# Loads of the first stage regrouped over two queues, and the last store of a transformer block cut in two

## The edit

x^T of groups 0 and 1 arrives in one transfer of 512 KB on SyncE's queue, right behind `pa`. The positions, 4 KB, go to ScalarE's queue, where x^T of group 0 was. SyncE no longer waits for `pa`. At the end the last tile is stored in two halves of 64 rows, one issued by SyncE and one by ScalarE.

```diff
         def _(sp):
             sp.dma_start(pa[:, :], pack_a).then_inc(in_pa, 16)
-            sp.dma_start(pos_sb[:, :], pos).then_inc(in_pos, 16)
+            sp.dma_start(xt[:, 0:2], xT[:, 0:2]).then_inc(in_xt[0], 16)
             sp.dma_start(wqkv[:, :, :], w_qkv).then_inc(in_wqkv, 16)
-            sp.wait_ge(in_pa, 16)
-            sp.dma_start(xt[:, 1], xT[:, 1]).then_inc(in_xt[1], 16)
             sp.dma_start(xk[:, 0:2 * CT, :], x_tok[:, 0:2 * CT]).then_inc(in_xk[0], 16)
             sp.dma_start(pb[:, :], pack_b).then_inc(in_pb, 16)
-            sp.dma_start(xt[:, 2:GROUPS], xT[:, 2:GROUPS]).then_inc(in_xt[2], 16)
+            sp.dma_start(xt[:, 2:GROUPS], xT[:, 2:GROUPS]).then_inc(in_xt[1], 16)
...
-            for c in range(CT):
-                t = TILES - CT + c
-                sp.wait_ge(final_ready, t + 1)
-                sp.dma_start(out_v[:, t, :], xk[:, t, :]).then_inc(out_done, 16)
-            sp.wait_ge(out_done, 16 * (GROUPS - 1 + CT))
+            t = TILES - CT
+            sp.wait_ge(final_ready, t + 1)
+            sp.dma_start(out_v[:, t, :], xk[:, t, :]).then_inc(out_done, 16)
+            t = TILES - 1
+            sp.wait_ge(final_ready, t + 1)
+            sp.dma_start(out_v[0:P // 2, t, :], xk[0:P // 2, t, :]).then_inc(out_done, 16)
+            sp.wait_ge(out_done, 16 * (GROUPS + CT))
...
         def _(act):
             act.dma_start(small[:, :], pack_s).then_inc(in_small, 16)
-            act.dma_start(xt[:, 0], xT[:, 0]).then_inc(in_xt[0], 16)
+            act.dma_start(pos_sb[:, :], pos).then_inc(in_pos, 16)
...
             high_hidden(g, CHUNKS - 1)
+            t = TILES - 1
+            act.wait_ge(final_ready, t + 1)
+            act.dma_start(out_v[P // 2:P, t, :], xk[P // 2:P, t, :]).then_inc(out_done, 16)
...
             def modulate_x(g):
                 pool.wait_ge(mod_ready[0], 1)
-                pool.wait_ge(in_xt[min(g, 2)], 16)
+                pool.wait_ge(in_xt[g // 2], 16)
```

More of the change, by code:

```diff
@@ L150, in block_program @@
         in_small, in_pos, in_pa, in_wqkv, in_pb = (sem(n) for n in ("in_small", "in_pos", "in_pa", "in_wqkv", "in_pb"))
-        in_xt = [sem(f"in_xt{n}") for n in range(3)]
+        in_xt = [sem(f"in_xt{n}") for n in range(2)]
         in_xk = [sem(f"in_xk{n}") for n in range(2)]
```

## The program it belongs to

```python
def ada_rms(x, t, w, tw):
    n = x * jax.lax.rsqrt(jnp.mean(jnp.square(x), axis=-1, keepdims=True) + EPS)
    return n * (w * (1.0 + t @ tw.T))[:, None, :]

h = ada_rms(x, time_emb, ln1_w, ln1_tw)
q, k, v = h @ Wq.T, h @ Wk.T, h @ Wv.T          # in heads of 32
q, k = apply_rope(q, pos_ids), apply_rope(k, pos_ids)
attn = softmax(q @ k.T / sqrt(32))              # within a batch of 32 tokens
x = x + (attn @ v) @ Wo.T
h = ada_rms(x, time_emb, ln2_w, ln2_tw)
return x + silu(h @ Wg.T) * (h @ Wu.T) @ Wd.T
```

## Where the time went without the edit

| | before |
|---|---|
| median time, 3 runs | 108.79 us |
| time of the profiled execution | 108.88 us |
| its span | 107.1 us |
| TensorE matmul busy | 102.3 us (96%) |
| VectorE busy | 72.7 us (68%) |
| ScalarE busy | 53.1 us (50%) |
| GpSimd busy | 51.8 us (48%) |
| moved by DMA | 7.66 MB |
| last `finish` on VectorE starts | 104.54 us |
| last store issued on SyncE | 104.99 us |

### Its profile

One profiled execution on the slowest core, in us unless ns is written; L12 is line 12 of the kernel. 1 busy time (PEld: TensorE's weight loads), 2 busy tenths in 40 slices (PEclk: granted clock), 3 DMA queues, 4 the chain that ended last, 5 costly groups with the idle time before them and its releaser, 6 DMA issues.

```text
span 107.1 us, 2359 instructions
## 1 busy us (share of the span) xinstructions
PE 102.3 (96%) x761; PEld 95.4 (89%) x761; DVE 72.7 (68%) x175; ACT 53.1 (50%) x141; POOL 51.8 (48%) x73
## 2 busy tenths in 40 slices
PE   5999789999999999999999999999999999999990
PEld 3876578769999999999999999999999999999990
DVE  1379779895876993698999837899954446556311
ACT  3155859997886246225762452346425524444300
POOL 1027494999999885205257351052523400555500
PEclk9999999999999999999999999999999999999999
DMA  2979999700000000000020000000200000200011
GB/s 61 280 196 317 422 418 421 294 18 0 0 3 0 6 0 0 0 0 6 0 101 0 0 0 9 0 0 0 98 6 0 0 0 0 101 6 0 0 49 49
DMA packets 3419, 7.66 MB, mean 72 GB/s; under 512 B 592, under 2 KB 1616, under 8 KB 3408
## 3 DMA queue, kind: packets, MB, share of 16 engines
q1 hardware_dynamic: 3120, 7.25, 18.4%
q10 hardware_dynamic: 288, 0.27, 1.1%
HBM read 6.47 MB, written 1.05 MB: 70 GB/s over the span
## 4 chain that ended last, share of the span: by engine, by line
PE 88%; DVE 7%; issue 2%; ACT 1%; DVEq 0%
PE ps_gu L412 43%; PE ps_a L375 4%; PE ps_a L283 4%; PE ps_a L285 4%; PE ps_d L283 4%; PE ps_d L284 4%; PE ps_a L284 4%; PE ps_d L285 4%; PE ps_s L385 3%; PE ps_d L292 3%; PE ps_t L385 2%; PE ps_s L342 2%; PE ps_t L301 2%; PE ps_s L348 2%; PE ps_t L394 1%
## 5 line engine op out<-in xcount | busy, mean ns | idle before, releaser
L1066 POOL TENSOR_TENSOR hf_l<-hf,hf_h 128x256 fp32r<-128x256 f32 x32 | 25.2, 790 | 38.7 <-ACT hf_h L951 38.7
L412 PE MATMUL ps_gu<-h_h,wgu_h 128*128 128x256 f32 x128 | 27.1, 293 | 0.0
L412 PE MATMUL ps_gu<-h_l,wgu_h 128*128 128x256 f32 x128 | 25.6, 282 | 0.0
L412 PE MATMUL ps_gu<-h_h,wgu_l 128*128 128x256 f32 x128 | 25.6, 281 | 0.0
L944 ACT ACTIVATE th<-ps_gu 128x256 f32<-128x256 f32 x32 | 12.2, 382 | 22.0 <-PE ps_gu L412 21.7
L412 PEld LDWEIGHTS ps_gu<-h_h,wgu_h 128*128 128x128 f32 x128 | 20.0, 189 | 0.8 <-ACT h_h L922 0.6
L728 DVE SCALAR_TENSOR_TENSOR sg<-th,ps_gu 128x256 f32<-128x256 f32 x32 | 13.3, 416 | 10.8 <-ACT th L944 10.6
L412 PEld LDWEIGHTS ps_gu<-h_h,wgu_l 128*128 128x128 f32 x128 | 19.7, 188 | 0.0
L412 PEld LDWEIGHTS ps_gu<-h_l,wgu_h 128*128 128x128 f32 x128 | 19.6, 188 | 0.0
L951 ACT ACTIVATE hf_h<-hf 128x256 fp32r<-128x256 f32 x32 | 13.2, 412 | 9.5 <-DVE hf L737 9.5
L737 DVE TENSOR_TENSOR hf<-sg,ps_gu 128x256 f32<-128x256 f32 x32 | 13.4, 419 | 0.9
(11 more groups left out here) (151 smaller groups left out, 184.5 us busy)
## 6 DMA issues: line engine op xcount, KB each, us to landing
wgu<-in_w_gu SPq DMA_DIRECT2D x4, 512.0 KB, 9.4
xk<-in_x_tok SPq DMA_DIRECT2D x2, 512.0 KB, 10.2
wd<-in_w_d SPq DMA_DIRECT2D x2, 512.0 KB, 10.8
out_x<-xk SPq DMA_DIRECT2D x3, 256.0 KB, 2.2
pb<-in_pack_b SPq DMA_DIRECT2D x1, 576.0 KB, 7.3
xt<-in_xT SPq DMA_DIRECT2D x1, 512.0 KB, 8.1
wqkv<-in_w_qkv SPq DMA_DIRECT2D x1, 320.0 KB, 4.8
pa<-in_pack_a SPq DMA_DIRECT2D x1, 288.0 KB, 3.0
```

The costliest lines, as they stand in the source:

```text
L412: mm = pe.matmul(ps_gu[:, n % RING, part, :], w[:, m, span(part * KH + k, 1, P)], h[:, k, :], start=(step == 0 and k == 0), stop=(step == ...
L1066: pool.tensor_tensor(hf_l[:, m], hf[:, m], hf_h[:, m].bitcast(F32), ALU.subtract).then_inc(hf_lo, 1)
```

## Expected

The prediction took the kernel, where the change acts, to be bound by its first three loads, then its last store. It summed 108.79 - 0.1 (start) - 0.1 (store) to 108.6 us, between 108.1 and 109.3.

## Measured

Change in run time: +3.3%.

The changed kernel takes 112.66 us, the median of six runs (112.22 to 114.36), against 108.94 for the kernel before over six runs. The ratio is 1.033 with an interval of 1.027 to 1.038: it is slower by 3.3%, or 3.7 us between the medians, where 108.6 us was forecast. Medians are of all runs of a kernel; ratios leave out the runs that lie more than 1.5% above its fastest.

What follows compares the result with a forecast made beforehand.

Steps and rivals of the forecast that it cites:

- a start earlier by 0.1: Start of the kernel: the first loads let it begin 0 to 0.2 us earlier, 0.1 in the middle.
- three arrivals at the start: TensorE's first pack (0.33 us idle), x^T of group 0 (waited for until 5.64), the projection's weights (0.1 us of slack).
- the store's term: End of the kernel: halving the last store on two queues saves 0.1 us, counted of 0.25 for 64 KB.
- The step on the queue's rate: Start: full slices reach about 420 GB/s, 256 KB more costs 0.6 us, the filled empty stretch gives most back.
- The step that nobody is hurt by earlier loads: Start: the other loads are issued earlier and nobody waited for them; no cost was counted.
- the 0.33 that it allowed at most: Start: with x^T of group 0 and the positions out of its way, the first pack lands up to 0.33 us earlier.
- The way to a slower time that the forecast named: Start: 256 KB at 196 GB/s delay the projection's weights 1.3 us, giving 109.9 us; slower by over 1% had chance 0.09.

## Review

### Why the prediction was wrong

The forecast was 108.6 us with a range up to 109.3, a start earlier by 0.1 and an end earlier by 0.1. The kernel took 112.66. Its picture of the bottleneck was right: three arrivals at the start were tight, and a shift of the start passed to the end, since from the first scores to the last store's issue both traces take 94.4 us. The rate of the queue, the wait for the positions, which it left out, and the sign of the store's term were wrong.

**The main cause** is the first stage: all of x^T of group 0, the weights of the first projection and the positions land late at once. The first projection starts at 8.18 us instead of 6.63, and TensorE, idle meanwhile, then gets half its clock. With VectorE and GpSimd getting in each other's way, the first scores come at 13.60 us instead of 10.55: 3.05 of the 3.5 us of span. The wait that ends last in the changed kernel's trace is that for the positions. Behind it VectorE computes `mod`, the factors of the modulation, at 7.37 instead of 5.67, which is 1.7 of the 3.05. From `mod` to the first scores it took 4.9 us before, 6.2 in the changed kernel, and 5.5 in each of two kernels in which the clock stayed full and VectorE and GpSimd met: the one with more dummy matmuls and the one with nothing changed but the positions and x^T of group 0 exchanged between the queues. So the meeting is about 0.6 us and the half clock about 0.8. Positions on time would not have saved these 3.05 us, as x^T and the weights were late as well.

**The step on the queue's rate failed.** The forecast took the third slice of the kernel before (196 GB/s) for a half-empty queue, priced 256 KB more at 420 GB/s, 0.6 us, and had filling the empty stretch give it back: weights at 6.3 to 6.7 us. With the queue full, that slice moved only 273 GB/s at nine tenths DMA share, and the weights landed at 7.4. At 273 GB/s the 256 KB are 0.96 us, about the 1.0 by which the weights were late. The profile of the kernel before had the sign: its DMA engines were busy seven tenths in that slice, and nine in the one before it, for 280 GB/s. By these, an estimate of a full third slice is 250 to 280 GB/s. The rate of 420 comes only later; why is not shown.

**The step that nobody is hurt by earlier loads failed too.** The forecast said that the other loads are issued earlier and nobody waited for them. With nothing changed but the removal of SyncE's wait for the first pack, the weights landed 0.9 us later, the first projection started at 7.45 and the kernel took 110.68 us, 1.1% more. In three traces with the wait and without the merged transfer the weights land 4.7 to 4.8 us after their issue, in the one without the wait 5.7. In the kernel before, the wait kept the later loads out of the weights' way. With x^T merged it did not help: with the wait the weights landed at 8.1 us, in the slowest run of its kernel, and without it at 7.4 to 8.4 in four traces.

**The positions were left out of the sum.** The forecast counted only that they get out of the first pack's way. The pack came 0.12 us earlier, against the 0.33 that it allowed at most, and 0.08 of that also came in another trace with the loads unchanged. Four kilobytes on ScalarE's queue took 5.0 us instead of 2.9, and VectorE takes the angle steps, which wait for the positions, ahead of the modulation that TensorE waits for. That is the program's order, and it stood in the kernel before. With the positions and x^T of group 0 exchanged alone, the kernel took 110.73 us, 1.2% more: the start came 1.14 us later, and VectorE's and GpSimd's work, which had stood one behind the other, now met, for another 0.74. When the other loads waited until the positions had landed, the same transfer took 2.7 us, so the cause is SyncE's large transfers beside it; that they meet at the shared DMA engines is inferred.

**The late arrivals hide each other.** In the changed kernel the weights at 7.4 would allow a start there, and the positions hold it back to 8.18. Putting the positions back alone brought no gain clear of the noise: 112.42 us, 2.2% above the kernel before with an interval of 0.9 to 3.6, and x^T then at 7.37. Each of three parts, the removed wait, the exchanged positions and the halved store, made the kernel before 1.0 to 1.2% slower by itself. That these sum to about the 3.3% of the whole is no proof that they add: in the trace with the halved store alone only 0.5 us came from the store, and most of the rest from positions that landed 1.1 us late with the loads unchanged. The other two may hold as much chance.

**The clock was not in the sum.** TensorE was busy 0.69 of the 2 us before the first projection, and then had a granted clock of 0.54 and 0.61 for 4 us. When 13 dummy matmuls kept the engine busy, the clock stayed full and the first scores came at 12.81 us instead of 13.60, though the first projection started 0.37 later: 0.8 us is what the half clock cost, on top of what VectorE and GpSimd lose beside each other. The clock isn't the main cause: three of the six runs of the changed kernel had a mean granted clock of 0.999 or more and still had spans of 109.8 to 110.4 us.

**The store's term had the wrong sign.** The forecast had 0.1 us saved by starting two halves on two queues. Each half took longer than a whole tile, 2.0 and 2.3 us against 1.7, and in the traces of all five kernels with halves the span ends 2.6 us or more after the issue, in those of the five others 2.1: 0.5 us lost. The slope between 256 and 128 KB (0.5 us) could not be carried on to two transfers at once. The Trainium skill's page "DMA: Bandwidth & Descriptors", section "Rules for kernel authors", advises against two transfers to disjoint halves of the partitions, as both use the same engines; that the halves gain nothing here agrees, and that they lose 0.5 us is this case's own number.

The way to a slower time that the forecast named, weights 1.3 us late and 109.9 us, was the 256 KB at 196 GB/s. It came close on the weights, which were 1.0 late, but the start waited for the positions. It lacked these, the clock, and the store.

What stays open: how much the merged transfer costs by itself, and why x^T landed at 6.4 in one and at 7.4 us in another trace of the same loads. Nor was the obvious remedy run, VectorE's angle steps placed behind the modulation, so that late positions hold nothing up.

### What to carry to other kernels

When the first loads are on the critical path, hold back what isn't needed yet: a wait on the issuing queue looks like lost time and can be what lets the needed loads through. A tiny load that something waits for can be slow beside large transfers of another queue; put it ahead of them where you can, and price it by who waits for it, not by its bytes. Before removing an idle stretch or adding one, look at what follows it on other engines: a later start can cost the clock and bring two engines together that had kept apart.

### What the runs showed of the hardware

- On ScalarE's queue, a transfer of 4 KB took 2.7 us from issue to landing beside one load of 288 KB on SyncE's, and 4.6 to 5.0 us beside several large loads there (three traces). On SyncE's queue it took 2.8 us in three traces with nothing large on ScalarE's, and 2.9, 3.8 and 4.0 us in three with 256 KB there.
- With its queue full, the core's DMA moved 264 to 314 GB/s in the second slice and 273 to 324 in the third, 407 to 413 in the fourth and about 420 in the fifth and sixth, in the changed kernel and in the one with only the wait removed; the DMA share was nine tenths or more in all of them.
- A load landed later when those behind it on the same queue were issued early: 320 KB took 4.7 to 4.8 us with SyncE's wait behind it (three traces) and 5.7 without (one), the same bytes ahead.
- Two stores of 64 KB at once, 64 rows each, landed in 2.0 and 2.3 us in four of five traces (2.1 and 3.0 in the fifth), one of 128 KB in 1.7.
- The granted clock fell, to 0.54 from 8 to 10 us, after 1.0 us of idle TensorE in one piece and 0.65 in another shortly before it (busy 0.69 of 2 us), and it stayed full in the kernel with the exchanged loads, where TensorE was busy 0.97 of the same 2 us.
- Beside a GpSimd `tensor_tensor` that reads SBUF, VectorE's `tensor_tensor` on 128x256 float32 took 1.27 us instead of 0.43, its `tensor_scalar` on 128x128 0.95 instead of 0.23, and its `scalar_tensor_tensor` on 128x128 1.14 instead of 0.28.
